# A wait after the four indirect transfers of each token tile, in the scatters and gathers of a mixture of experts

### Which function is being tuned?

```python
q = elu(x @ Wq + bq) + 1;  k = elu(x @ Wk + bk) + 1;  v = x @ Wv + bv   # 16 heads of 16
kv = einsum('bhsd,bhse->bhde', k, v)
attn = einsum('bhsd,bhde->bhse', q, kv)
x = layernorm(x + sigmoid(x @ Wg + bg) * attn @ Wo + bo)
scores = softmax(x @ gate_w.T)              # 16 experts in 4 groups
indices = top_k(scores within the best 2 groups, 4)
c = zeros(T, 16).at[arange(T)[:, None], indices].add(weights)
a = silu(einsum('td,edi->tei', x, w1)) * einsum('td,edi->tei', x, w3)
y = einsum('tei,eid,te->td', a, w2, c)
z = silu(x @ ws1) * (x @ ws3) @ ws2
out = layernorm(x + y + z)
```

### What does the change do?

After the four scatters of a tile, GpSimd waits until all scatters of the batch so far have arrived. After the four gathers of a tile, it waits until they have arrived. Everything else stays, the order of instructions too.

```diff
@@ def dispatch(b, tiles):
                     for j in range(TOP_K):
                         pool.indirect_dma_start(xs_dram[w], bass.IndirectOffsetOnAxis(ap=slots[:, b, t, j:j + 1], axis=0),
                                                 x_all[:, b, t, :], None).then_inc(dispatched[b], 16)
+                    pool.wait_ge(dispatched[b], 16 * TOP_K * (t + 1))
@@ def gather(k):
                     pool.indirect_dma_start(y_got[i][:, j, :], None, ys_dram[w],
                                             bass.IndirectOffsetOnAxis(ap=result_of[:, b, t, j:j + 1], axis=0)
                                             ).then_inc(y_gathered[i], 16)
+                pool.wait_ge(y_gathered[i], 16 * TOP_K * (k // RING + 1))
```

### Where does the old version spend its time?

The page is one execution under the profiler, slowest core; times in us unless marked ns, Lnnn a source line. Parts: engine busy times, 40 slices in busy tenths (PEclk is TensorE's granted clock), DMA queues, the critical chain, the costliest instruction groups (busy, mean ns, idle before and its releaser), DMA issues.

```text
span 678.1 us, 13670 instructions
## 1 busy us (share of the span) xinstructions
PE 491.9 (73%) x3596; PEld 358.7 (53%) x3619; DVE 449.2 (66%) x1228; ACT 294.6 (43%) x561; POOL 328.2 (48%) x348
## 2 busy tenths in 40 slices
PE   3989855739198898799995099999889989864300
PEld 1555534425164555687774078887767777442200
DVE  3587574947667977767774045558889864495774
ACT  3454534244136434266664056666556656211000
POOL 3335265848767767771000000066477600677773
PEclk9999796959699897899998589999999999999655
DMA  6303662553647333487665466689898874333443
GB/s 196 106 31 86 210 204 84 173 175 109 236 152 238 120 123 118 134 261 224 197 205 170 145 207 205 207 257 260 245 310 267 283 239 149 92 117 112 120 124 102
DMA packets 98904, 118.58 MB, mean 175 GB/s; under 512 B 9761, under 2 KB 88625, under 8 KB 98865
## 3 DMA queue, kind: packets, MB, share of 16 engines
q1 hardware_dynamic: 86032, 84.55, 39.1%
q0 software_dynamic: 12288, 33.57, 15.8%
q10 hardware_dynamic: 544, 0.00, 0.0%
HBM read 55.17 MB, written 62.91 MB: 174 GB/s over the span
## 4 chain that ended last, share of the span: by engine, by line
PE 32%; POOL 20%; DVE 15%; issue 13%; DMA 7%; SPq 6%; ACT 5%; DVEq 0%; ACTq 0%; POOLq 0%
POOL expert_in L434 6%; DMA kv<-expert_in 4%; POOL wa_stage L444 4%; PE t L1313 4%; POOL we_lo L417 4%; PE h_odd L1126 3%; PE h_even L1126 3%; PE h_odd L1128 3%; PE h_odd L1127 3%; PE h_even L1128 3%; PE h_even L1127 3%; PE t L1133 2%; DVE x_all L1035 2%; POOL gate L444 2%; POOL rstd L411 2%
## 5 line engine op out<-in xcount | busy, mean ns | idle before, releaser
L434 POOL DMA_INDIRECT expert_in<-x_all,slots x128 | 128.6, 1004 | 41.0 <-issue 36.3
L444 POOL DMA_INDIRECT q_fm<-expert_out,result_of x32 | 31.9, 996 | 183.4 <-DMA expert_out<-q_exp 172.3
L1004 DVE TENSOR_TENSOR xsT_lo<-t,xsT_hi 128x512 bf16<-128x512 f32 x96 | 66.1, 689 | 61.7 <-ACT xsT_hi L592 61.0
L1313 PE MATMUL t<-ident,kv 128*128 128x128 f32 x384 | 59.2, 277 | 30.3 <-DMA kv<-expert_in 29.5
L444 POOL DMA_INDIRECT wa_stage<-expert_out,result_of x64 | 63.4, 990 | 19.2 <-issue 18.4
L592 ACT ACTIVATE xsT_hi<-t 128x512 f16<-128x512 f32 x96 | 56.5, 589 | 34.9 <-PE t L1313 34.9
L613 ACT ACTIVATE wa_hi<-x_sb 128x256 f16<-128x256 f32 x96 | 40.0, 417 | 64.7 <-DVE x_sb L1015 63.5
L1313 PEld LDWEIGHTS t<-ident,kv 128*128 128x128 f32 x384 | 45.3, 143 | 33.8 <-DMA kv<-expert_in 31.9
L1133 PE MATMUL t<-ident,x_sb 128*128 128x128 f32 x64 | 13.9, 387 | 62.0 <-DVE xT_lo L644 55.2
L1126 PE MATMUL h_even<-xsT_hi,we_hi 128*128 128x256 f16 x192 | 52.9, 275 | 7.1 <-issue 6.8
L1126 PE MATMUL h_odd<-xsT_hi,we_hi 128*128 128x256 f16 x192 | 53.4, 278 | 3.7 <-issue 2.6
(11 more groups left out here) (210 smaller groups left out, 1433.3 us busy)
## 6 DMA issues: line engine op xcount, KB each, us to landing
kv<-expert_in SPq DMA_DIRECT2D x96, 256.0 KB, 3.3
expert_out<-k_min SPq DMA_DIRECT2D x48, 256.0 KB, 3.4
expert_out<-q_exp SPq DMA_DIRECT2D x48, 256.0 KB, 2.9
expert_in<-wa_stage SPq DMA_DIRECT2D x16, 512.0 KB, 5.3
expert_in<-wa_stage SPq DMA_DIRECT2D x32, 256.0 KB, 2.2
stage<-in_L_ffn_w SPq DMA_DIRECT2D x48, 128.0 KB, 2.4
x_in<-in_L_attn_x SPq DMA_DIRECT2D x8, 512.0 KB, 4.3
out<-gated SPq DMA_DIRECT2D x8, 512.0 KB, 3.4
```

The costliest lines, as they stand in the source:

```text
L434: pool.indirect_dma_start(xs_dram[w], bass.IndirectOffsetOnAxis(ap=slots[:, b, t, j:j + 1], axis=0), x_all[:, b, t, :], None).then_inc(dis ...
L444: pool.indirect_dma_start(y_got[i][:, j, :], None, ys_dram[w], bass.IndirectOffsetOnAxis(ap=result_of[:, b, t, j:j + 1], axis=0)).then_inc ...
L1004: dve.tensor_tensor(xsT_lo[r % 2][:, :, :], t_bank[r % 2][:, :].rearrange("p (c n) -> p c n", c=KC), xsT_hi[r % 2][:, :, :], ALU.subtract) ...
L1313: last = pe.transpose(t_bank[r % 2][:, c * 2 * P + i * P:c * 2 * P + (i + 1) * P], xs[r][:, i, c * P:(c + 1) * P], ident[:, :])
```

### What were the times without the change?

| of the profiled execution | |
|---|---|
| its own time | 679.89 us |
| span in the profile | 678.1 us |
| TensorE matmul busy | 491.9 us (73%) |
| VectorE busy | 449.2 us (66%) |
| ScalarE busy | 294.6 us (43%) |
| GpSimd busy | 328.2 us (48%), in 348 instructions |
| scatters (L434) | 128 instructions, 128.6 us busy |
| gathers (L444) | 128 instructions, 126.8 us busy in three groups (63.4, 31.9, 31.5) |
| chain that ended last | PE 32%, POOL 20%, DVE 15%, issue 13%, DMA 7% |

### What happened to the run time?

Run time went up by 15.0%.

The changed kernel takes 782.85 us (median of 10 runs, 778.7 to 784.41), the kernel before 680.51 us beside it (10 runs). The ratio is 1.1504, with a 95% interval of 1.1474 to 1.1533: 102 us slower. The profiled execution has a span of 778.5 us.

What follows compares the result with a forecast made beforehand. The prediction took GpSimd's instruction order to bound the kernel in three places: attention 52 us, second wave 20 us and tail 35 us sum to 107 us. 680.7 + 107 = 788 us, less 3 us, gave 785 us, range 740 to 815.

Steps and rivals of the forecast that it cites:

- 3 us were taken off the sum: Whole kernel: from 680.7 + 107 = 788 us the prediction took off 3 us, giving 785 us.
- The size of a wait: Every scattered or gathered tile: a wait of 2.6 us, assuming the issue to be the instruction's end.
- 52 us said: Attention: GpSimd paces the batches; 54 us of waits less slack, put at 52 us for a little overlap.
- 22 x 2.6 = 57 us: Attention: 22 scattered tiles stand ahead of the last attention norm, each with a 2.6 us wait, 57 us together.
- less the 3 us of slack: Attention: GpSimd's 3.0 us in three waits for the norms' input come off the 57 us, leaving 54 us.
- 20 us said: Second wave: three stores behind 14 gathered tiles, at most 14 x 2.6 = 36 us, taken as 20 us.
- SyncE's queue stores a finished batch before further expert loads, so gathers hold up the experts: Second wave: expert loads queue behind finished batches' stores, which stand behind gathered tiles; at most 36 us, taken as 20 us.
- taken off for other waits and for the loads' lead: Second wave: at most 36 us cut to 20 us, since gathers also wait for buffers and loads have some lead.
- 35 us said: Tail: 39 us of waits among the 16 tiles of gathers, some hidden behind VectorE, put at 35 us.
- 15 waits at 2.6 us are 39 us: Tail: 15 of the 16 gathered tiles' waits count, 39 us; the last is awaited by VectorE anyway.
- some is hidden behind VectorE: Tail: part of the 39 us of waits is hidden behind VectorE, leaving 35 us.
- The strongest way to another side: Tile-by-tile transfers land and issue sooner, VectorE and loads gain GpSimd's loss: 678 us; faster by over 0.3% got 0.02.

### Why the prediction came out right, and which of its steps did not

The main cause of the 102 us: GpSimd now stands idle after each tile's four indirect transfers until the last has landed, in three stages where its order sets the pace: the attention with its scatters, the second wave of experts with the first wave's gathers, and the tail with the last 16 tiles' gathers. With the same waits moved one tile back, so that four more issues (about 5 us) cover each landing, the kernel took 682.57 us, a ratio of 1.0015 to the kernel before (0.9991 to 1.0038). The direction, the three stages and the total (785 us said, 782.85 measured) were right. The terms were 52, 20 and 35 us, and the trace shows 44, 29 and 29: their errors partly cancelled, and 3 us were taken off the sum without a reason given. That the total came within about 2 us is luck; that GpSimd's idle time in three places would cost about 100 us was not.

TensorE's mean granted clock was lower too in these stages (0.90 to 0.83, 1.00 to 0.91, 0.75 to 0.68), and no run separates it. GpSimd's added idle time alone, worked out below, comes to about 41, 30 and 29 us of the 44, 29 and 29, which leaves the clock a few microseconds of the attention.

**The size of a wait.** I put it at 2.6 us, the median from issue to landing, and took the landing to begin at the end of the issuing instruction. It begins at the start. The timeline of GpSimd in the changed kernel, around one scattered tile and the waits beside it (start, length, engine, line, operation; in brackets the idle time before it):

```profile
145.63 0.96 POOL L434 DMA_INDIRECT expert_in<-x_all,slots  x1 [0.30 <-issue]
153.20 0.96 POOL L434 DMA_INDIRECT expert_in<-x_all,slots  x1 [6.61 <-DMA expert_in<-x_all,slots]
...
157.00 0.96 POOL L434 DMA_INDIRECT expert_in<-x_all,slots  x1 [0.30 <-issue]
...
159.49 0.20 POOL L409 TENSOR_TENSOR var_eps<-mv,eps 128x4 f32<-128x4 f32 x1 [1.53 <-DMA expert_in<-x_all,slots]
```

The chain that ended last has the landing of that last scatter (start, length):

```profile
157.00 2.42 DMA expert_in<-x_all,slots
```

The last scatter starts at 157.00 us, it has landed 2.42 us later, and the next instruction starts at 159.49 us: 0.96 us of the landing lie under the instruction, and 1.53 us are idle. The Trainium skill, "Perfetto Trace Analysis", section "DMA Instruction — SWDGE (GPSIMD)", says that the profiler ends such an instruction when its descriptors are generated, not when the data has moved; the trace agrees, with 0.96 us for the instruction and 2.42 us for the landing. The skill's "DMA: Bandwidth & Descriptors", section "Anatomy of one DMA — SWDGE (gpsimd) path", gives 2.0 us plus the bytes over 436e3 for one transfer; an estimate by it for these 131 KB is 2.3 us, and the shortest landing here is 2.4 us.

So a quiet wait is shorter than I said. The 2.6 us came near the attention's mean (2.42 us) all the same, by luck, because others are long. The 6.61 us above fall where SyncE loads weights and the next batch and stores zeros. The transfers of the changed kernel between 140 and 156 us (the first line is the busy share of the DMA engines in tenths, in 40 slices; at the end KB of each and median us to landing):

```profile
DMA  6979688999999999999999998799940000002600
...
expert_in<-wa_stage SPq DMA_DIRECT2D x4, 512.0 KB, 4.7
x_in<-in_L_attn_x SPq DMA_DIRECT2D x1, 512.0 KB, 7.9
...
expert_in<-x_all,slots POOLq DMA_INDIRECT x7, 4.8
```

There a scatter takes a median 4.8 us to land. That the other traffic is what slows it fits the rows, and no run took that traffic away.

**Attention: 52 us said, 44 measured.** The steps "22 x 2.6 = 57 us" and "less the 3 us of slack". The waits for the scatters' landings between 95 and 300 us, by who waited, in the changed kernel (us, times):

```profile
  POOL expert_in L434: 40.6, 14
  POOL var_eps L409: 9.5, 6
  POOL we_lo L417: 3.1, 2
```

That is 53.2 us in the 22 waits, which are those of the 22 tiles, a mean of 2.42 us. 14 of them stand in place of a 0.3 us gap: 49 us net. The slack was 7.7 us and not 3.0. Beside the norms' 3.0 us, GpSimd had waited in the kernel before (90 to 310 us) for VectorE's slot numbers in front of scatters:

```profile
POOL expert_in L434 <- DVE slots L787: 4.7, 4, 1.9
```

That is a second wait that I left out, and both are gone from the trace after. 49 - 7.7 is about 41 us. That GpSimd paces the attention shows in VectorE's waits for the norms, 90 to 310 us, before and after:

```profile
DVE x_sb L692 <- POOL rstd L411: 21.0, 3, 7.8
DVE x_sb L694 <- POOL rstd L411: 71.7, 6, 21.8
```

With the waits behind the scatters alone, the experts' first transposes came 41.4 us later and the kernel took 720.62 us, 39.3 us more.

**Second wave: 20 us said, 29 measured, by another way than I gave.** The step "SyncE's queue stores a finished batch before further expert loads, so gathers hold up the experts" is wrong. With these stores issued about 11 us later in that queue, the changed kernel took 782.61 us, no change, and SyncE shows no wait for a finished batch in this stage. It is VectorE that carries GpSimd's pace into the experts: it adds gathered rows and norms at fixed places among the experts' work, and stood 23.4 us in three waits for the norms. TensorE, on the experts' work, stood for VectorE in turn, in three waits of a kind that the kernel before does not show (485 to 651 us of the changed kernel):

```profile
PE y L1341 <- DVE wa_lo L1026: 25.7, 3, 9.2
```

Moving the norms one tile forward moved the wait to the gathered rows and gained nothing (785.24 us). GpSimd's batch of four gathered tiles went from 24.1 us (484.19 to 532.31 us, two batches) to 33.7 us (533.72 to 601.14 us), and three such batches are 29 us longer. With the waits one tile late it was 23.3 us (489.49 to 536.18 us). A gather lands later here (485 to 650 us of the changed kernel) than in the tail, where the median is 3.0 us, and the waits for gathers came to 41.4 us in 13, 3.2 us each:

```profile
DMA to landing us min/median/max: 3.4/4.1/4.8
```

The term was too small because too much was taken off for other waits and for the loads' lead. GpSimd's slack in the kernel before (440 to 580 us) lay in three waits for these norms' inputs:

```profile
POOL var_eps L409 <- DVE mv L678: 11.5, 3, 7.4
```

The rest was paid: all of GpSimd's idle time among these gathers, its waits for the experts' rows ahead of them left out, rose from 32.7 to 62.6 us, by 29.9 us, and the stage grew by 29.2.

**Tail: 35 us said, 29 measured.** The steps "15 waits at 2.6 us are 39 us" and "some is hidden behind VectorE". GpSimd's waits in the changed kernel from 651 us on:

```profile
POOL gate L445 <- DMA q_fm<-expert_out,result_of: 9.3, 4, 3.0
POOL wa_stage L445 <- DMA gate<-expert_out,result_of: 8.1, 4, 2.1
POOL wa_stage L445 <- DMA wa_stage<-expert_out,result_of: 8.1, 4, 2.1
POOL var_eps L409 <- DMA wa_stage<-expert_out,result_of: 7.4, 4, 1.9
```

These are 32.9 us in 16 waits, 2.06 us each. Twelve of them replace a gap of 0.3 us: 32.9 - 3.6 = 29.3 us, and the stage grew by 29.4. So nothing was hidden behind VectorE, and the error was the size of a wait, against which one wait too few was counted: the 16th counts too, since the norm behind the last tile stands in GpSimd's order behind it. From the last gather to the end of the span it is 12.8 us before and 14.7 us after.

The strongest way to another side, that transfers sent tile by tile land so much sooner that others gain what GpSimd loses, did not come: the scatters' median landing went from 2.6 to 2.5 us.

### What carries over to other kernels?

A wait in an engine's own order for a transfer that it has just issued cost here the landing less what the issuing instruction itself covered, and only where that engine set the pace; count the awaited transfers up to each point that others wait for, and take off every wait of that engine that was there before, not one of them. The same wait one tile later, behind further issues, cost nothing here that is clear of noise (682.57 us). And where a late engine holds up others, read who waits for what in that stage: the loss can go through an engine that only meets it (VectorE), and moving the meeting point doesn't bring it back.

### What did the runs show of the hardware that I had not expected?

From an indirect transfer's issue on GpSimd to its landing, the time counts from the start of the 0.96 us instruction, and it depends on the stage: a median 2.5 us for the scatters, 4.1 us for the gathers beside the experts' loads and stores, 3.0 us for the gathers of the tail, and up to 7.3 us for a scatter beside SyncE's transfers of 512 KB; that those are what slows it is not shown. GpSimd issues one every 1.26 us, so four issues outlast most landings.
